# Reordering Q, K, V and the first loads of a fused attention and FFN kernel

### What is the reference?

```python
Q = (x @ Wq.T).reshape(b, s, 16, 64)          # K, V alike
scores = einsum('bshd,bstd->bsht', Q, K) / 8   # 16 x 16 per token
out = einsum('bsht,bstd->bshd', softmax(scores), V).reshape(b, s, 1024)
x = layernorm(x + out @ Wfc.T)
# FFN: three cycles over x
gf = global_net(x.mean(axis=1))
for _ in range(3):
    tf = coupling_net(out)                     # 1024-1024-512-256-1, gelu
    coupling = 0.1 + range * (0.7 * gf + 0.3 * tf - 0.5) * 2
    out = out + coupling * twist(out)
x = layernorm(x + out)
```

### What was edited?

V is made one block ahead: round zero makes Q, K and V of block zero, then V of block one; rounds one to six make Q and K of their block and V of the next; round seven makes Y of FFN block zero instead, and Z follows in round eight. All lags shrink, and scores start in slot 12. x of block zero and Wq, Wk, Wv are loaded as plain f32, in 14 pieces of 1 MB through four buffers, and VectorE casts them. The output weights are loaded when the casts are done. The first FFN weights are loaded in slot 52, where they were loaded in slot 118. K is staged in token order, and the V store writes 128-byte pieces while the gather reads 512-byte pieces.

```diff
-LAG_S = 17
-LAG_T = 19
-LAG_FC = 23
-LAG_X = 25
-NSLOT = 151
+LAG_S = 12
+LAG_T = 14
+LAG_FC = 19
+LAG_X = 21
+NSLOT = 147
...
+        elif r == 0:
+            for ch in (2 * p, 2 * p + 1):
+                add_dense("QKVV"[ch // 8], ch // 24, ch % 8, t)
         elif r < NB and p in QKV_ORD:
             for ch in (2 * QKV_ORD[p], 2 * QKV_ORD[p] + 1):
-                add_dense("VQK"[ch // 8], r, ch % 8, t)
+                if ch < 16:
+                    add_dense("QK"[ch // 8], r, ch % 8, t)
+                elif r + 1 < NB:
+                    add_dense("V", r + 1, ch % 8, t)
+                else:
+                    add_dense("Y", 0, ch % 8, t)
+        elif r == NB and p in QKV_ORD and f < 8:
+            add_dense("Z", 0, f, t)
+            f += 1
...
+    F0 = [at("F0%d" % i, 2048, F32, o) for i, o in enumerate((147712, 155904, 139392, 49152))]
...
                                bass.AP(QX, o, [[8192, 72], [4, 128]]),
-                               bass.AP(KX, o, [[8192, 72], [4, 128]]),
+                               bass.AP(KX, uu * 512 + g * 8, [[8192, 72], [32, 16], [1, 8]]),
...
+            if a == 0 and kind in "QK" and c % 2 == 0:
+                te.wait_ge(sCV, (3 if kind == "Q" else 7) + c // 2)
+            if a == 0 and kind == "V":
+                te.wait_ge(sCV, 12 + 2 * (c % 2))
...
                 if kind == "V":
-                    l = xT[a % 2][:, k * 512 + (c // 2) * 128: k * 512 + (c // 2) * 128 + 128]
+                    l = bass.AP(xT[a % 2], k * 512 + c // 2, [[4096, 128], [4, 128]])
...
                 if v >= 2:
-                    a.wait_ge(dVs[v % 2], 64 * (v // 2))
+                    a.wait_ge(dVs[v % 2], 16 * (v // 2))
...
             elif kind == "K":
-                a.activation(bass.AP(Ks, c * 32, [[4096, 128], [256, 16], [1, 32]]),
-                             src.rearrange("p (u t) -> p u t", u=16), AF.Copy).then_inc(sEV, 1)
+                a.activation(bass.AP(Ks, c * 32, [[4096, 128], [256, 16], [8, 4], [1, 8]]),
+                             src.rearrange("p (u i g) -> p u g i", u=16, g=4), AF.Copy).then_inc(sEV, 1)
...
+        for i in range(14):                       # VectorE
+            v.wait_ge(dF[i % 4], 16 * (i // 4 + 1))
+            if i < 2:
+                v.tensor_copy(xT[0][:, i * 2048:(i + 1) * 2048], F0[i % 4][:, :]).then_inc(sCV, 1)
+            else:
+                w = (wq, wk, wv)[(i - 2) // 4]
+                v.tensor_copy(bass.AP(w, (i - 2) % 4 * 256, [[8192, 128], [1024, 8], [1, 256]]),
+                              F0[i % 4][:, :].rearrange("p (k c) -> p k c", k=8)).then_inc(sCV, 1)
...
+        g.wait_ge(sCV, 14)                        # GpSimd
+        g.wait_ge(dXT[1], 16)
+        g.dma_start(wfc[:, :], dwfc.ap()).then_inc(dWF, 16)
...
-            if t == 118:
-                g.wait_ge(sDN, IDX[("V", NB - 1, 7)] + 1)
+            if t == 52:
                 g.dma_start(w1[:, :], dw1.ap()).then_inc(dW1, 16)
-            if t == 127:
+            if t == 123:
                 g.wait_ge(sDN, IDX[("K", NB - 1, 7)] + 1)
                 g.dma_start(w2[:, :], dw2.ap()).then_inc(dW2, 16)
...
-            for i in range(4):                    # store_v
-                row = (b % 2) * 512 + (tt * 4 + i) * 4
-                s.dma_start(bass.AP(vD, row * D, [[64 * D, 8], [D, 4], [1, D]]),
-                            Vs[v % 2][i * 32:(i + 1) * 32, :]).then_inc(dVs[v % 2], 16)
+            s.dma_start(bass.AP(vD, (b % 2) * 512 * D + tt * 64, [[4096, 128], [256, 16], [1, 64]]),
+                        Vs[v % 2][:, :].rearrange("p (h d) -> p h d", h=16)).then_inc(dVs[v % 2], 16)
...
-                s.dma_start(bass.AP(V2[b % 2], h * 8 * 4160, [[4160, 8], [64, 64], [1, 64]]),
-                            bass.AP(vD, (b % 2) * 512 * D + (2 * (h % 8) + h // 8) * 64, [[64 * D, 8], [D, 64], [1, 64]])
-                            ).then_inc(dVl[b % 2], 16)
+                s.dma_start(bass.AP(V2[b % 2], h * 8 * 4160, [[4160, 8], [256, 16], [1, 256]]),
+                            bass.AP(vD, (b % 2) * 512 * D + (2 * (h % 8) + h // 8) * 256,
+                                    [[4096, 8], [32768, 16], [1, 256]])).then_inc(dVl[b % 2], 16)
...
+        for i in range(14):                       # SyncE
+            if i >= 4:
+                s.wait_ge(sCV, i - 3)
...
+            s.dma_start(F0[i % 4][:, :], src).then_inc(dF[i % 4], 16)
...
+            if t == 4:
+                s.wait_ge(sEV, EVN[IDX[("Q", 0, 7)]])
+                shuffle(Qs, QX, 0)
+                shuffle(Qs, QX, 1)
+            if t == 8:
+                s.wait_ge(sEV, EVN[IDX[("K", 0, 7)]])
+                shuffle(Ks, KX, 0, 0, 4)
+                shuffle(Ks, KX, 0, 4, 4)
+                shuffle(Ks, KX, 1)
+            if 9 <= t <= 16:
+                store_v(t - 9)
+            if t == 13:
+                gather_v(0)
+            if t == 17:
+                gather_v(1)
+            if 1 <= b < NB - 1 and p in (11, 13, 14, 15):
+                store_v(4 * b + 4 + (11, 13, 14, 15).index(p))
+            if 2 <= b < NB and p == 0:
+                gather_v(b)
...
+            if 1 <= b < NB and p == 10:
+                s.wait_ge(sEV, EVN[IDX[("K", b, 7)]])
+                shuffle(Ks, KX, 0, 4, 4)
+            if 1 <= b < NB and p == 12:
+                s.wait_ge(sS, 16 * b)
                 shuffle(Qs, QX, 1)
                 shuffle(Ks, KX, 1)
```

More of the change, by code:

```diff
@@ L21 @@
 NEG = -1.0e30
-LAG_S = 17
-LAG_T = 19
-LAG_FC = 23
-LAG_X = 25
-NSLOT = 151
+LAG_S = 12
[3 more added lines that the diff above has]
+NSLOT = 147
 QKV_ORD = {0: 0, 1: 1, 2: 2, 4: 3, 5: 4, 6: 5, 8: 6, 9: 7, 10: 8, 12: 9, 13: 10, 14: 11}
-F_FIRST = {0: 2, 1: 1, 2: 1}
 DENSE = []
@@ L137, in build_nc @@
     Vs = [at("Vs%d" % i, 1024, BF16, 205056 + 2048 * i) for i in range(2)]
-    w1 = at("w1", 8192, BF16, 32768)
+    F0 = [at("F0%d" % i, 2048, F32, o) for i, o in enumerate((147712, 155904, 139392, 49152))]
+    w1 = at("w1", 8192, BF16, 147712)
     w1n = at("w1n", 4096, BF16, 0)
@@ L149, in build_nc @@
     ctmp = at("ctmp", 128, F32, 30080)
-    yY = [at("Y0", 4096, F32, 147712), at("Y1", 4096, F32, 98304)]
+    yY = [at("Y0", 4096, F32, 32768), at("Y1", 4096, F32, 98304)]
     zZ = [at("Z0", 4096, F32, 81920), at("Z1", 4096, F32, 114688)]
@@ L214, in build_nc @@
                          "sG", "sM", "sV", "sA", "sFN", "sCO", "sWN", "sGC", "sMB", "sB"))
+    sCV = sem("sCV")
     sRS, sCF, sPAD = sem("sRS"), sem("sCF"), sem("sPAD")
-    dXT, dWA, dQK, dVs, dVl = sems("dXT", 2), sems("dWA", 4), sems("dQK", 2), sems("dVs", 2), sems("dVl", 2)
+    dXT, dQK, dVs, dVl = sems("dXT", 2), sems("dQK", 2), sems("dVs", 2), sems("dVl", 2)
+    dF, dWF = sems("dF", 4), sem("dWF")
     dXR, dSst, dX1, dX1L = sems("dXR", 2), sems("dSst", 2), sems("dX1", 2), sems("dX1L", 2)
@@ L286, in dense @@
             if c == 0:
[L287 to L290, removed]
+                if kind == "V" and a > 0:
+                    te.wait_ge(dXT[a % 2], 16 * ((a + 1) // 2))
                 if kind == "FC":
                     if a == 0:
-                        te.wait_ge(dWA[3], 16)
+                        te.wait_ge(dWF, 16)
                     te.wait_ge(sAVe, 4 * a + 4)
@@ L489, in evict @@
             elif kind == "K":
-                a.activation(bass.AP(Ks, c * 32, [[4096, 128], [256, 16], [1, 32]]),
-                             src.rearrange("p (u t) -> p u t", u=16), AF.Copy).then_inc(sEV, 1)
-            else:
+                a.activation(bass.AP(Ks, c * 32, [[4096, 128], [256, 16], [8, 4], [1, 8]]),
+                             src.rearrange("p (u i g) -> p u g i", u=16, g=4), AF.Copy).then_inc(sEV, 1)
+            else:
+                if b == 0 and kind == "Y" and c == 0:
+                    a.wait_ge(sDN, IDX[("V", NB - 1, 7)] + 1)
                 if b == 0 and kind == "Z":
@@ L860, in vector_program @@
                 token_sum(jr // 4)
-            if t == 126:
+            if t == 119:
                 v.wait_ge(dW1, 16)
@@ L898, in load_x @@
         def load_x(b):
-            if b >= 2:
+            if b == 1:
+                g.wait_ge(sCV, 8)
+            if b == 2:
+                g.wait_ge(sDN, IDX[("V", 0, 7)] + 1)
+            if b >= 3:
                 g.wait_ge(sDN, IDX[("K", b - 2, 7)] + 1)
@@ L979, in coefficients @@
             g.tensor_scalar(cf[:, 12:16], w(30), -1.0, None, ALU.mult).then_inc(sCF, 1)
[L981 to L984, removed]
         load_x(1)
@@ L988, in gpsimd_program @@
         g.dma_start(ident[:, :], did.ap()).then_inc(dID, 16)
-        g.dma_start(wfc[:, :], dwfc.ap()).then_inc(dWA[3], 16)
         g.memset(mhalf[:, :], -0.5)
@@ L993, in gpsimd_program @@
         g.drain()
+        g.wait_ge(sCV, 14)
+        g.wait_ge(dXT[1], 16)
+        g.dma_start(wfc[:, :], dwfc.ap()).then_inc(dWF, 16)
         for t in range(NSLOT):
-            if t % 16 == 0 and 2 <= t // 16 + 1 < NB:
-                load_x(t // 16 + 1)
-            if t == 118:
```

(49 more changed lines are left out.)

### What does the profiler show before the change?

The page is one execution under the profiler, slowest core; times in us unless marked ns, Lnnn a source line. Parts: engine busy times, 40 slices in busy tenths (PEclk is TensorE's granted clock), DMA queues, the critical chain, the costliest instruction groups (busy, mean ns, idle before and its releaser), DMA issues.

```text
span 1262.7 us, 22264 instructions; the slowest of 8 cores (1252.2 to 1262.7 us)
## 1 busy us (share of the span) xinstructions
PE 1063.8 (84%) x5914; PEld 529.7 (42%) x5914; DVE 683.9 (54%) x1216; ACT 766.2 (61%) x2065; POOL 161.9 (13%) x381
## 2 busy tenths in 40 slices
PE   0367998989989899999995869999999999999740
PEld 0123554545545555455553434444443434344210
DVE  0000565656656566566663664755748393846662
ACT  0122776666766766667663665758776777768642
POOL 1000000000000000000010000041505041231411
PEclk9778999999999999999997989999999999999875
DMA  9966547665577563664799112031423234131325
GB/s 155 167 106 91 96 122 170 132 133 96 134 174 122 127 144 112 166 134 119 161 179 198 51 67 60 1 85 29 140 68 101 78 90 133 36 101 34 107 70 175
DMA packets 190488, 140.93 MB, mean 112 GB/s; under 512 B 134664, under 2 KB 163592, under 8 KB 188432
## 3 DMA queue, kind: packets, MB, share of 16 engines
q1 hardware_dynamic: 187424, 117.58, 37.6%
q0 software_dynamic: 2944, 21.92, 11.0%
HBM read 94.24 MB, written 50.38 MB: 115 GB/s over the span
## 4 chain that ended last, share of the span: by engine, by line
PE 54%; DVE 12%; DMA 12%; issue 11%; ACT 8%; SPq 1%; DVEq 1%; ACTq 0%; POOLq 0%; POOL 0%
PE D L318 35%; DMA v_scr<-Vs 6%; PE S L340 4%; PE S L237 3%; DVE tmp L785 3%; DMA KX<-Ks 3%; PE T L340 2%; PE AV L340 2%; DMA wv<-wv 2%; PE AV L265 2%; ACT Pe L471 2%; DVE Z L802 2%; PE T L250 1%; PE X L356 1%; ACT h L540 1%
## 5 line engine op out<-in xcount | busy, mean ns | idle before, releaser
L471 ACT ACTIVATE Pe<-S,nm 128x128 bf16<-128x128 f32 x512 | 181.3, 369 | 140.5 <-DVE nm L713 140.2
L318 PE MATMUL D<-xT,w 128*128 128x512 bf16 x768 | 186.1, 382 | 0.7
L318 PE MATMUL D<-wv,xT 128*128 128x512 bf16 x512 | 124.5, 391 | 52.1 <-DMA wv<-wv 29.3
L713 DVE TENSOR_REDUCE nm<-S 128x4 f32<-128x512 f32 x128 | 88.0, 687 | 128.2 <-PE S L237 126.5
L732 DVE CAST attT<-AV 64x256 bf16<-64x256 f32 x128 | 53.5, 418 | 175.5 <-ACT attT L513 174.4
L318 PE MATMUL D<-wfc,attT 128*128 128x512 bf16 x512 | 129.4, 399 | 19.1 <-DVE attT L732 19.1
L340 PE MATMUL S<-h,w 128*128 128x512 bf16 x384 | 116.3, 385 | 25.7 <-ACT h L540 25.4
L318 PE MATMUL D<-xT,wq 128*128 128x512 bf16 x512 | 122.0, 384 | 8.4 <-ACT Vs L483 8.4
L318 PE MATMUL D<-xT,wk 128*128 128x512 bf16 x512 | 119.7, 379 | 0.0
L318 PEld LDWEIGHTS D<-xT,w 128*128 128x128 bf16 x768 | 74.6, 98 | 91.0 <-issue 4.7
L506 ACT ACTIVATE PT<-T 128x512 bf16<-128x512 bf16 x128 | 76.5, 598 | 59.3 <-PE T L250 58.8
(11 more groups left out here) (127 smaller groups left out, 1766.0 us busy)
## 6 DMA issues: line engine op xcount, KB each, us to landing
xr<-xr SPq DMA_DIRECT2D x32, 512.0 KB, 5.5
s_scr<-s SPq DMA_DIRECT2D x32, 512.0 KB, 3.8
sL<-s_scr SPq DMA_DIRECT2D x32, 512.0 KB, 4.8
out<-oT SPq DMA_DIRECT2D x32, 384.0 KB, 4.8
xT<-xT POOLq DMA_DIRECT2D x8, 1024.0 KB, 11.2
v_scr<-Vs SPq DMA_DIRECT2D x128, 64.0 KB
V<-v_scr SPq DMA_DIRECT2D x128, 64.0 KB
QX<-Qs SPq DMA_DIRECT2D x32, 256.0 KB, 4.8
```

Source lines behind the costliest of these rows:

```text
L318: mm = te.matmul(out, l, r, start=(k == 0), stop=(k == 7))
L471: ins = a.activation(Pe[u % 2][:, g * 128:(g + 1) * 128], S[u % 2][:, g * 128:(g + 1) * 128], AF.Exp, bias=nm[:, j:j + 1], scale=1.0, accu ...
L713: v.tensor_reduce(nm[:, j:j + 4], S[u % 2][:, :].rearrange("p (g t) -> p g t", g=4), AX.X, ALU.max, negate=True).then_inc(sNM, 1)
```

### How fast was the old version?

| what | before |
|---|---|
| time, median of 3 runs | 1263.79 us (1260.49 to 1265.71) |
| profiled execution: its own time / span of the slowest core | 1264.3 / 1262.7 us |
| busy PE / ScalarE (ACT) / VectorE (DVE) / GpSimd (POOL) | 84% / 61% / 54% / 13% |
| TensorE waits, whole span: dense on ScalarE's V eviction | 31.2 us in 2 waits, longest 22.8 |
| dense on the load of the V weights | 29.3 us in 1 wait |
| scores on the K shuffle | 22.6 us in 2 waits: 9.0 near 110 us, 13.6 between 640 and 770 us |
| granted TensorE clock, 190 to 590 us | 0.96 to 1.00 |
| software DMA queue (casting loads) | 21.92 MB, 11.0% of 16 engines' span |
| hardware DMA queue | 117.58 MB, 37.6% |

### What was predicted before the run?

The prediction took TensorE as the limit in the steady rounds, with the start as the exception. Its terms summed as 1264 - 31 (start) - 17 (K order) + 6 (costs) = 1222 us; it predicted 1220 us, range 1193 to 1246.

### Did it help?

Run time went down by 1.3%.

The changed kernel took 1247.91 us (median of four runs, 1244.19 to 1248.68) against 1262.14 us for the kernel before (median of four runs): 14 us by the medians. The ratio is 0.9869, 95% interval 0.9834 to 0.9904, some 17 us.

The account below looks back on a forecast made before the run.

Parts of the forecast that it names:

- same: Outcome class in the prediction's chances: same 0.03, beside faster 0.93 and slower 0.04.
- The start: Up to the first weighted sum: put at 100 us (88 to 112) instead of 131.44, a gain of 31 us.
- The V weights: Loads at the start: x, Q and K there by 42 us, all 14.7 MB by 60 us, from near 0.27 MB/us.
- some of the old wait returns: At the start: output weights load across block zero's V stores, bringing back part of ScalarE's former 26.52 us wait; no separate size.
- The gather: At the start: follows block zero's V matmuls (14 us) and stores, before the first weighted sum at 100 us; no separate size.
- K in token order: Score matmuls: streaming runs of eight closes the gap from 0.63 to 0.38 us per four; 17 of 27 us counted.
- 110 slots bound by TensorE: Steady rounds: TensorE sets some 110 slots, so closing the score gap in all would save 27 us; 17 counted.
- The costs: Counted against the change, 6 us together: one more slot, slower V stores in 128-byte pieces, earlier load of first FFN weights.
- the stall in front of the last block: Before the last attention block: the 13.6 us stall should stay, other FFN weights still loading beside the last K shuffle.
- the extra slot: One more slot from the first scores to the last transpose, part of the 6 us of costs.
- the earlier FFN weights: Earlier load of the first FFN weights, part of the 6 us of costs.
- The rival: Slow V stores make ScalarE wait about 8 us each round, 56 in all; scores gain nothing; 1300 us; chance of slower 0.04.

### Why was the prediction wrong?

The direction was right, the size was not: 1220 us was forecast, with a range of 1193 to 1246, against 1247.91 measured (a gain of 44 us forecast, 14 measured). A change of less than 2%, which is "same" in the prediction's chances, had been given 0.03. The main cause is in the start, where most was expected and nothing gained: the casting load of the output weights, started when the casts were done, ran beside the last small transfers. With that load held back the kernel took 1231.63 us. The gain that was measured came from the steady attention rounds, and much of it was not foreseen.

**The start, forecast at -31 us, measured at +4 us on the slowest core and 0 on the median one.** This is the step that failed most: the first weighted sum was put at 100 us and came at 133.1 us, where it came at 131.4 before. Three terms were too small.

- The V weights were to be there at 60 us; the last cast began at 70.3 us. The rate was about right. The estimate divided only x, Q, K and V (14.7 MB) by it, but x of block one, the masks and the identity (2.7 MB as f32) are loaded in the same stretch: 17.4 MB in 70 us, 0.25 MB/us. By this sum they account for about 10 us; no run moved them.
- The prediction said that some of the old wait returns when the output weights load beside the V stores, and put no separate time to it. It is the main cause: with the output weights (and the x load behind them) held back until V of block zero was gathered, the kernel was 17 us faster by the ratios, and the first weighted sum came at 116.0 us. These loads did not only delay the stores; SyncE's own issue of six K shuffles took 20.9 us instead of 9.7, and the first V store stands behind them in program order.
- The gather was folded into one term with the stores. Without any casting load beside it, it still took 20 us from first issue to weighted sum. In the old order, V first, it ran while Q and K were made, as the timeline of the kernel before shows (28 to 137 us, for SyncE and for TensorE); in the new one V comes last, and TensorE waited 21.49 us for the gathered V.

```profile
84.30 15.69 SPq L1038 DMA_DIRECT2D V<-v_scr  x16
...
79.69 14.06 PE L318 MATMUL D<-xT,wq 128*128 128x512 bf16 x56 [8.39 <-ACT Vs L483]
93.59 13.98 PE L318 MATMUL D<-xT,wk 128*128 128x512 bf16 x64
```

**K in token order, forecast at -17 us, worth about 6 us.** The gap of the score matmuls closed as forecast: four went from 0.63 to 0.39 us. Wrong was the step "110 slots bound by TensorE". Once TensorE's work in four slots fell, VectorE's did not: a group of four slots that nothing held up went from 18.73 to 18.48 us, though TensorE's rows add up to some 17.0 us (eight dense chunks of 1.73, four times 0.68 for scores, transposes and weighted sums, 0.45 for the transposes of x1). Before the change the same sum, with 0.24 us more in each slot, gave 18.0 of 18.73 us, so TensorE already had some slack. With the K order alone undone the kernel took 1255.44 us and the group 18.72 us. With 0.86 us of VectorE's row statistics left out, the group fell by 0.84 us to 17.64 and the kernel took 1224.67 us. So a chain through VectorE, in the slot with an output projection, sets the steady rate: residual and statistics stand ahead of the next unit's row maximum. VectorE was busy for only 54% of the time before, but that share says nothing on the order in which it takes its work.

**The costs, forecast at +6 us, were a gain of some 14 us.** Slower V stores were counted against the change, and the prediction overlooked that the old rounds already lost time to them: units 4 to 108, 26 groups of four slots, took 20.2 us more than 26 undisturbed groups, of which the changed kernel kept 12.4. That these were waits for V staging tiles is shown on the old kernel: with four tiles instead of two, 1.7 us were left, and the whole kernel took 1240.67 us. ScalarE's waits for V stores were 13.4 us before (135 to 640 us) and 2.0 us after (120 to 640 us). The groups that still take longer in the changed kernel are mostly waits for the K shuffle (11.5 us of TensorE's time, 137 to 640 us). The waits in this order, what waited, for what, us in total, times, longest us:

```profile
ACT Vs L483 <- DMA v_scr<-Vs: 13.4, 5, 3.2
...
ACT Vs L495 <- DMA v_scr<-Vs: 2.0, 3, 0.7
...
PE S L247 <- DMA KX<-Ks: 11.5, 5, 3.2
```

Which part of the change did this, V a block ahead or one store in place of four, was not separated. The rest, 3.8 us before the last block and 2.0 us after it, was not traced to one edit; the stall in front of the last block did stay, as forecast (11.4 us against 13.6). The costs of the extra slot and of the earlier FFN weights were not measured apart; the stretch from the last unit to the end, which holds the extra slot, was not longer (514.9 us against 515.5).

That the kernel was faster at all is therefore partly luck: on the slowest core the two terms forecast as gains came to some 2 us together (4 lost at the start, 6 won by the K order), and the rest was a term that had been counted as a cost.

**The rival, a slower kernel because ScalarE waits 8 us a round for slow V stores,** did not occur: that wait shrank to the 2.0 us above.

The Trainium skill bears on two of these points. "DMA: Bandwidth & Descriptors", section "Queues, rings and completion order", says that each DMA engine goes round-robin between the queues it has work for. The trace is in line with it: beside a load on GpSimd's queue SyncE needed 20.9 us to issue its six shuffles, and 9.7 without; in which order an engine served the queues, no run shows. "SBUF — State Buffer", section "Door 1: The DMA port swizzle", says that accesses with two hits in one 16-byte line run at full bandwidth, so that bf16 could be strided for free up to eight elements; here it is otherwise for the streamed operand, where a stride of four elements took 0.63 us for four matmuls and runs of eight 0.39.

### What carries over to other kernels?

When a start is reordered, add up all bytes of the stretch, and follow the one queue that issues the small dependent transfers: here a large load on another queue doubled the time in which it issued six of them (9.7 to 20.9 us), so start what is needed last when the last small transfer has landed. An engine at 84% busy need not be the limit: look at whether the next unit's first operation is ready and waits its turn on another engine, as the row maximum did here for 2.35 us behind the residual and the statistics. Where a producer waits for the store of its own staging tile, try more tiles before reordering the schedule: here two more in the old kernel brought it to 0.979 of its time, and the whole change to 0.987.

### What did the runs show of the hardware?

A DMA-issuing instruction on SyncE can itself last long: in the changed kernel's chain of waits (0 to 137 us) one issue of a K shuffle stands with 11.10 us and one issue of a V weight piece with 13.77 us, so the semaphore waits between the issues are not the whole cost of the queue:

```profile
42.16 13.77 SPq L1113
...
75.81 11.10 SPq L1068
```

A streamed operand with a stride of four bf16 elements cost 0.24 us more for four 128-column matmuls than one in runs of eight (0.63 against 0.39 us), while the stationary Q, strided in both kernels, cost nothing visible beside it (0.39 us, like the contiguous weighted sum). That was at a granted clock of 1.00. At 0.50, in the start, the strided scores took 0.64 us (119.98 us, before) and those in runs of eight 0.63 us (101.02 us, after): the strided ones took as long at the higher level of the clock as at the lower one, and gained nothing from it (by starts, the next operation followed after 0.45 us at both levels, and for the runs of eight after 0.43 us at 0.50 and 0.23 at 1.00).
